# A vision block with a mixture of experts on one core: part two's routing weights by DMA through DRAM, shorter distances, another place for a table load

## The chip, the cores and the metric

One Trainium2 chip; the kernel runs on 1 of its cores. The metric is the device time in microseconds (us). Three runs of the kernel before gave 128.46, 128.46 and 128.81 us, median 128.46.

## The reference, cut to what matters

Sixteen images become 37 tokens each of width 192 (36 patches and a class token), so 592 tokens in all. One block with two post-normalised halves follows, and the result is 592 x 192.

```python
h = patches @ W_emb + b_emb; h = concat(cls, h) + pos
h = layernorm(h + attention(h))                    # 12 heads, causal, softmax
logits = h @ Wr + br                               # 8 experts
top_vals, top_idx = top_k(logits, 2); w = softmax(top_vals)
gu = minimum(h @ Wgu[e] + bgu[e], 7)               # for each expert e, gate and up 192 wide
gate, up = gu[:192], maximum(gu[192:], -7)
act = (up + 1) * gate * sigmoid(1.702 * gate)
down = act @ Wd[e] + bd[e]
out = layernorm(h + sum over the two chosen e of w[e] * down[e])
```

All eight experts are computed for every token here. The weight of an expert (zero where it isn't chosen) is multiplied into the inner activation, and so the sum over experts is done by one long accumulation.

## The kernel before, in words

Every engine has its program written out by hand, with semaphores between them. Fp32 matrices are split into a high and a low part, so each product takes three to five matmuls.

The experts are the part that the change touches. The 8 x 192 = 1536 inner columns are FT = 12 tiles of 128 rows. The tokens are two parts: part one is 256 tokens (token tiles 0 and 1), part two 336 tokens (token tiles 2, 3 and 4, the last with 80 rows). A pair (part, inner tile) is a unit u; units 0 to 11 are part one, 12 to 23 part two. A unit passes through these steps:

- PE `gate_up(u)` (L1141): ten matmuls (L1157) into two banks. It waits until DVE's `gates(u-2)` has emptied them.
- DVE `gates(u)` (L846): bias and clip from the banks to `gate` (L855) and `up` (L861).
- ACT Silu on `gate` (L588).
- PE `spreads(u)` (L1169): one matmul (L1180) of a 0/1 matrix `sel_sb` with the routing weights `route_st` (8 rows high part, 8 rows low part), so that each of the 128 inner rows gets its expert's weight for every token. ACT copies it to the ring `spread`, times 1/1.702 (L599).
- POOL `weighted(u)` (L413): `glu` = silu x spread (L420).
- DVE `hidden(u)` (L864): `hid` = max(up, -6) x glu (L873).
- ACT `hidden_hi(u)` (L573): rounds `hid` to the high part (L579).
- POOL `hidden_lo(u)` (L423): the low part (L429); for the last two units on DVE (L876, L882).
- PE `down(u)` (L1183): three matmuls (L1203) for each of the part's token tiles, accumulated over twelve units. The first unit of a part adds the bias (L1199), two matmuls for each tile.

Each engine runs one loop over steps u. Which unit a stage treats in step u is set by tuples (lag, first step, steps at which one more unit is taken): at lag 3, step u treats unit u-3, and each listed step shortens the lag by one from there on. Before, SPREAD has lag 3, HIDDEN and LO lag 4 and DOWN lag 6, and only at steps 22 to 24 SPREAD, HIDDEN and LO catch up. The loop has 30 steps: 24 with a `gate_up`, 6 with `down` only. In step 24 PE also adds the residual (L1243).

Around the loop: `choose(part, steps)` on DVE (L785) finds the two top experts from the router's logits; `shares(part)` on ACT (L458) turns their gap into two weights with Tanh; `share_out(part)` on DVE (L823) builds `route`; `routes(part)` on PE (L1160) transposes it; `route_rounded` on ACT and `route_rests` on DVE split it. For part one this happens ahead of the loop and in its first three steps, for part two in steps 8 to 12. The router's matmuls for part two (`router_logits(1, ...)`) stand in steps 5, 6 and 7. `deviations` (L442) takes square roots on ACT for the first normalisation. At the end, DVE's `sum_stats` and ACT's Sqrt (L605, L612) lead to `results` and the stores on SP. SP has nothing to issue between the last weights and the first store. ACT's table loads are placed automatically where the function set changes.

Of the kernel before, what the change touches and what calls it, by code (L numbers as in the profile page):

```python
# [21 lines left out]
F32 = mybir.dt.float32  # L22
# [7 lines left out]
P = 128  # L30
# [49 lines left out]
def part_range(part):  # L80

    a, b = PARTS[part]
    return a * P, min(b * P, TOKENS) - a * P


def build_program(nc, x_t, w_emb, small, w_qk, w_v, w_o, sel, w_experts, out):
    with ExitStack() as ctx:
        def sb(stack, name, shape, dt=F32):
            return stack.enter_context(nc.sbuf_tensor(name, shape, dt))
# [57 lines left out]
        with ExitStack() as att:  # L147
# [21 lines left out]
            prob_sum = sb(att, "prob_sum", [PAIR_TOKENS, 2, HEADS])  # L169
            prob_inv = sb(att, "prob_inv", [PAIR_TOKENS, 2, HEADS])  # L170
        NMAX = part_range(1)[1]
        GU_RING, RING = 7, 7
        gate = sb(ctx, "gate", [P, GU_RING, NMAX])
        up = sb(ctx, "up", [P, GU_RING, NMAX])
        silu = sb(ctx, "silu", [P, RING, NMAX])
        spread = sb(ctx, "spread", [P, RING, NMAX])
        glu = sb(ctx, "glu", [P, RING, NMAX])
        hid = sb(ctx, "hid", [P, RING, NMAX])
        hid_hi = sb(ctx, "hid_hi", [P, RING, NMAX], F32R)
# [40 lines left out]
        split_hi, split_done = sem("split_hi"), sem("split_done")  # L220
        wv_hi_done, wv_lo_done, sel_done = sem("wv_hi_done"), sem("wv_lo_done"), sem("sel_done")
        spread_ps, gate_ps, up_ps = sem("spread_ps"), sem("gate_ps"), sem("up_ps")
        spread_done, gate_done, up_done, silu_done = (
            sem(n) for n in ("spread_done", "gate_done", "up_done", "silu_done"))
        glu_done, hid_done, hid_lo_last = sem("glu_done"), sem("hid_done"), sem("hid_lo_last")
# [11 lines left out]
        UNITS = len(units)  # L237


        SPREAD = (3, 3, (22, 23))  # L240
        HIDDEN = (4, 4, (23, 24))
        LO = (4, 4, (23, 24))
        DOWN = (6, 6, ())

        def router_weights():
            return sm[:, COL["wr_a"][0]:COL["wr_b"][1]].rearrange("d (r e) -> d r e", r=2)
# [39 lines left out]
        GATE_BANK, UP_BANK = (0, 2), (1, 6)  # L286
        DOWN_BANK = (4, 4, 5, 7, 4)

        def spread_bank(u):

            return 7 if 3 <= u < FT and u % 2 else 3
# [20 lines left out]
        @block.sync  # L312
        def _(sp):
            sp.dma_start(we_raw[:, 0, :], w_emb[:, 0, :]).then_inc(we_first_in, 16)
            for c in range(CHUNKS):
                sp.dma_start(x_raw[:, c, :], x_t[:, c, :]).then_inc(x_in[c], 16)
                if c == 0:
                    sp.dma_start(we_raw[:, 1:, :], w_emb[:, 1:, :]).then_inc(we_in, 16)
            sp.dma_start(wqk_raw[:], w_qk).then_inc(wqk_in, 16)
            sp.dma_start(sm[:], small).then_inc(small_in, 16)  # L320
            sp.dma_start(wv_raw[:], w_v).then_inc(wv_in, 16)
            sp.dma_start(sel_raw[:], sel).then_inc(sel_in, 16)
            for k in range(PIECES):
                if k >= STAGES:
                    sp.wait_ge(split_done, k - STAGES + 1)
                sp.dma_start(stage[:, k % STAGES, :], w_experts[:, k // 2, k % 2 * PIECE:(k % 2 + 1) * PIECE])\
                    .then_inc(stage_in[k], 16)
                if k == STAGES - 1:
                    sp.dma_start(wo_sb[:], w_o).then_inc(wo_in, 16)

            def store(n, a, b):
                sp.dma_start(out[a * P:b * P, :].rearrange("(i t) d -> t i d", t=P), result[:, a:b, :])\
                    .then_inc(out_done[n], 16)

            sp.wait_ge(result_done, 2)
            store(0, 0, 2)
            sp.wait_ge(last_done, 1)
            sp.dma_start(out[(TILES - 1) * P:TOKENS, :], result[0:LAST, TILES - 1, :]).then_inc(out_done[1], 16)
            sp.wait_ge(result_done, 4)
            store(2, 2, 4)  # L340
            for n in range(3):
                sp.wait_ge(out_done[n], 16)
# [3 lines left out]
        def _(pool):  # L346
# [50 lines left out]
            for p in range(PAIRS):  # L397
# [10 lines left out]
                if p < PAIRS - 2:  # L408
                    split_lo(p + 2)
            for k in range(PAIRS, PIECES):  # L410
                split_lo(k)

            def weighted(u):  # L413
                n = part_range(units[u][0])[1]
                r = u % RING
                pool.wait_ge(silu_done, u + 1)
                pool.wait_ge(spread_done, u + 1)
                if u >= RING:
                    pool.wait_ge(hid_done, u - RING + 1)
                pool.tensor_tensor(glu[:, r, 0:n], silu[:, r, 0:n], spread[:, r, 0:n], ALU.mult)\  # L420
                    .then_inc(glu_done, 1)

            def hidden_lo(u):  # L423
# [17 lines left out]
        def _(act):  # L441
# [26 lines left out]
            def route_rounded(part):  # L468
                a, b = PARTS[part]
                act.wait_ge(route_ps, part + 1)  # L470
                act.activation(route_st[0:EXPERTS, a * P:b * P],
                               bank[ROUTER_BANK[part]][0:EXPERTS, 0:(b - a) * P],
                               ACT.Copy).then_inc(route_hi_done, 1)
# [93 lines left out]
            deviations(3)  # L567
            split_hi_piece(PIECES - 1)
            deviations(4)
            shares(0)  # L570


# [8 lines left out]
            for u in range(LAST_STEP):  # L581
                if u < UNITS:
                    part, t = units[u]
                    n = part_range(part)[1]
                    act.wait_ge(gate_done, u + 1)
                    if u >= RING:
                        act.wait_ge(glu_done, u - RING + 1)
                    act.activation(silu[:, u % RING, 0:n], gate[:, u % GU_RING, 0:n], ACT.Silu, scale=ALPHA)\  # L588
                        .then_inc(silu_done, 1)
                if u == 2:  # L590
                    route_rounded(0)
                if u == 12:
                    route_rounded(1)
                for v in due(u, SPREAD):
                    n = part_range(units[v][0])[1]
                    act.wait_ge(spread_ps, v + 1)
                    if v >= RING:
                        act.wait_ge(glu_done, v - RING + 1)
                    act.activation(spread[:, v % RING, 0:n], bank[spread_bank(v)][:, 0:n], ACT.Copy,  # L599
                                   scale=1.0 / ALPHA)\  # L600
                        .then_inc(spread_done, 1)
                for v in due(u, HIDDEN):
                    if v == UNITS - 2:
                        act.wait_ge(mv2_done, 2)
                        act.activation(std[:, 0:2], mv[:, 0:2, 1], ACT.Sqrt, bias=eps[:]).then_inc(std2_done, 1)  # L605
                    hidden_hi(v)
                if u == 3:
                    h1_rounded(1)
                if u == 9:
                    shares(1)  # L610
            act.wait_ge(mv2_done, TILES)
            act.activation(std[:, 2:TILES], mv[:, 2:TILES, 1], ACT.Sqrt, bias=eps[:]).then_inc(std2_done, 1)  # L612
# [8 lines left out]
        def _(dve):  # L621
# [308 lines left out]
            choose(0, [1])  # L930
            norm_stats(4)
            choose(0, [2])
            norm_apply(4)
            choose(0, [3, 4])
            for u in range(LAST_STEP):
                if u < UNITS:
                    gates(u)
                if u == 0:
                    share_out(0)
                if u == 2:  # L940
                    route_rests(0)
                if u == 4:
                    h1_rests(1)
                if u in (8, 9, 10):
                    choose(1, [(0, 2, 4)[u - 8]])
                for v in due(u, HIDDEN):
                    hidden(v)
                for v in due(u, LO):
                    if v >= UNITS - LO_ON_DVE:
                        hidden_lo(v)  # L950
                if u in (8, 9):
                    choose(1, [(1, 3)[u - 8]])
                if u == 10:
                    share_out(1)
                if u == 12:
                    route_rests(1)

                if u == FIRST_PART_DOWN:
                    sum_h1(0)
                    sum_h1(1)  # L960
                if u == FIRST_PART_DOWN + 2:
                    sum_stats(0, 1)
            results(0, (0, 1))
            sum_stats(2, 3, 4)
            dve.wait_ge(mv2_done, TILES)
            results(1, (2, 3))
# [3 lines left out]
        def _(pe):  # L970
# [265 lines left out]
            for u in range(LAST_STEP):  # L1236
                if u < UNITS:
                    gate_up(u)
                if u == UNITS:

                    for i in range(*PARTS[1]):
                        rows = LAST if i == TILES - 1 else P
                        pe.matmul(acc(i), ident[:, 0:rows], h1[:, i, :], start=False, stop=False,  # L1243
                                  skip_group_check=True)

                if u == 2:
                    turn_h1(1)
                    routes(0)
                for v in due(u, SPREAD)[:1]:
                    spreads(v)  # L1250
                if u in (5, 6, 7):
                    router_logits(1, (u - 3,))
                for v in due(u, DOWN):
                    down(v)
                for v in due(u, SPREAD)[1:]:
                    spreads(v)
                if u == 11:
                    routes(1)


_OUTS = [((TOKENS, D), "float32")]
# [100 lines left out]
```

## Time and profile before

| what | value |
|---|---|
| median of the runs | 128.46 us (128.46 to 128.81) |
| the profiled execution's own time | 128.37 us |
| its span, first to last instruction | 126.6 us |
| mean granted TensorE clock | 0.996 of full speed |
| busy: PE / DVE / POOL / ACT | 114.2 / 98.6 / 87.0 / 72.6 us |
| the chain that ended last, by engine | PE 58%, DVE 20%, issue 7%, ACT 4%, DMA 3%, POOL 3% |
| DMA queue, bytes in all | 8.66 MB, of which almost nothing after 55 us |

The span is shorter than the time: 1.8 us lie around it. A line of the profile names the source line, the engine, the tile written and those read, the shapes, and in brackets the idle time of the engine just before, with what ended it. PE's matmul durations overlap each other, so PE's pace is read from the starts or from the chain of waits.

### The profile page before, as it was taken

The numbers are of one execution on the slowest core, as the hardware profiler recorded it, in microseconds if no ns is written. First come the engines' busy times: TensorE is split into PE (matmuls) and PEld (weight loads), VectorE is DVE, ScalarE is ACT, GpSimd is POOL, SyncE is SP. The second block draws the span as 40 slices with busy tenths as digits, with TensorE's granted clock in tenths as the row PEclk, the third lists the DMA queues.
The fourth block names the chain that finished last, engine by engine and source line by source line (L and its number), as shares of the span: only waits on it lengthen the run. The fifth ranks groups of instructions, "written<-read, shape, count | busy, mean of one in ns | idle before, by whom it ended". The sixth has DMA issues, their size and how long they took to land.

```text
span 126.6 us, 2738 instructions
## 1 busy us (share of the span) xinstructions
PE 114.2 (90%) x955; PEld 107.0 (85%) x955; DVE 98.6 (78%) x244; ACT 72.6 (57%) x167; POOL 87.0 (69%) x93
## 2 busy tenths in 40 slices
PE   6888989999899999999799999899999999996740
PEld 2377978998899999899798999899999999995640
DVE  5989988979967388789979969986568484596771
ACT  4395837836666656877863645466546445568110
POOL 8799956992999857957025976575676577799400
PEclk9999999999999999999999999999999999999998
DMA  3999920016155443000000000000000000000012
GB/s 86 363 397 335 375 76 5 0 29 201 12 165 166 120 114 99 20 5 0 0 0 3 5 3 0 0 0 5 0 0 0 3 5 0 3 0 0 0 62 82
DMA packets 4160, 8.66 MB, mean 68 GB/s; under 512 B 443, under 2 KB 1419, under 8 KB 4147
## 3 DMA queue, kind: packets, MB, share of 16 engines
q1 hardware_dynamic: 4146, 8.50, 20.6%
q8 instruction: 7, 0.11, 0.4%
q14 instruction: 7, 0.05, 0.1%
HBM read 8.04 MB, written 0.45 MB: 67 GB/s over the span
## 4 chain that ended last, share of the span: by engine, by line
PE 58%; DVE 20%; issue 7%; ACT 4%; DMA 3%; POOL 3%; POOLq 1%; SPq 1%; DVEq 1%; ACTq 0%
PE bank L1157 22%; PE bank L1203 10%; PE bank L1019 4%; PE bank L1072 4%; PE bank L1056 4%; DMA we_raw<-w_emb 3%; DVE x_lo L636 3%; PE bank L1097 3%; PE bank L1083 2%; PE bank L1180 2%; POOL probs L403 1%; DVE shifted L725 1%; PE bank L1051 1%; DVE hid L873 1%; PE bank L1134 1%
## 5 line engine op out<-in xcount | busy, mean ns | idle before, releaser
L420 POOL TENSOR_TENSOR glu<-silu,spread 128x256 f32<-128x256 f32 (+1 forms) x24 | 21.3, 888 | 18.5 <-ACT spread L599 9.2
L391 POOL TENSOR_TENSOR experts_lo<-stage,experts_hi 128x704 fp32r<-128x704 f32 x12 | 20.1, 1684 | 1.6 <-ACT experts_hi L509 1.6
L429 POOL TENSOR_TENSOR hid_lo<-hid,hid_hi 128x256 fp32r<-128x256 f32 (+1 forms) x22 | 18.7, 852 | 1.7 <-ACT hid_hi L579 1.7
L855 DVE TENSOR_SCALAR gate<-bank,sm 128x256 f32<-128x256 f32 (+1 forms) x24 | 12.6, 523 | 8.7 <-PE bank L1157 8.4
L588 ACT ACTIVATE silu<-gate 128x256 f32<-128x256 f32 (+1 forms) x24 | 10.7, 450 | 14.1 <-DVE gate L855 14.1
L1203 PE MATMUL bank<-experts_hi,hid_hi 128*128 128x192 f32 (+1 forms) x60 | 16.2, 269 | 1.8 <-POOL hid_lo L429 1.8
L579 ACT ACTIVATE hid_hi<-hid 128x256 fp32r<-128x256 f32 (+1 forms) x24 | 10.8, 450 | 10.3 <-DVE hid L873 10.3
L1203 PE MATMUL bank<-experts_hi,hid_lo 128*128 128x192 f32 (+1 forms) x60 | 16.2, 270 | 0.0
L1203 PE MATMUL bank<-experts_lo,hid_hi 128*128 128x192 f32 (+1 forms) x60 | 16.2, 269 | 0.0
L1157 PE MATMUL bank<-h_ahi,experts_hi 128*128 128x256 f32 (+1 forms) x48 | 15.0, 313 | 0.8 <-DVE gate L855 0.8
L873 DVE SCALAR_TENSOR_TENSOR hid<-up,glu 128x256 f32<-128x256 f32 (+1 forms) x24 | 15.0, 635 | 0.0
L861 DVE TENSOR_SCALAR up<-bank,bu 128x256 f32<-128x256 f32 (+1 forms) x24 | 12.5, 522 | 2.8 <-PE bank L1157 2.4
L1157 PE MATMUL bank<-h_ahi,experts_lo 128*128 128x256 f32 (+1 forms) x48 | 14.3, 298 | 0.0
L1157 PE MATMUL bank<-h_bst,experts_lo 128*128 128x256 f32 (+1 forms) x48 | 14.3, 298 | 0.0
L1157 PE MATMUL bank<-h_bst,experts_hi 128*128 128x256 f32 (+1 forms) x48 | 14.3, 297 | 0.0
L1157 PE MATMUL bank<-h_alo,experts_hi 128*128 128x256 f32 (+1 forms) x48 | 14.3, 297 | 0.0
L1203 PEld LDWEIGHTS bank<-experts_hi,hid_hi 128*128 128x128 f32 (+1 forms) x60 | 10.9, 182 | 2.3 <-POOL hid_lo L429 2.2
L403 POOL TENSOR_TENSOR probs<-expd,prob_inv 74x444 f32<-74x444 f32 x8 | 7.4, 928 | 5.3 <-DVE prob_inv L732 2.8
L1203 PEld LDWEIGHTS bank<-experts_lo,hid_hi 128*128 128x128 f32 (+1 forms) x60 | 11.0, 183 | 0.0
L1203 PEld LDWEIGHTS bank<-experts_hi,hid_lo 128*128 128x128 f32 (+1 forms) x60 | 10.9, 182 | 0.0
L539 ACT ACTIVATE expd<-shifted 74x444 f32<-74x444 f32 x8 | 4.6, 574 | 10.1 <-DVE shifted L725 10.1
L599 ACT ACTIVATE spread<-bank 128x256 f32<-128x256 f32 (+1 forms) x24 | 9.6, 401 | 1.2 <-PE bank L1180 1.2
(166 smaller groups left out, 345.1 us busy)
## 6 DMA issues: line engine op xcount, KB each, us to landing
stage<-w_experts SPq DMA_DIRECT2D x12, 352.0 KB, 3.2
x_raw<-x_t SPq DMA_DIRECT2D x6, 296.0 KB, 5.2
we_raw<-w_emb SPq DMA_DIRECT2D x1, 480.0 KB, 4.3
wqk_raw<-w_qk SPq DMA_DIRECT2D x1, 384.0 KB, 6.3
out<-result SPq DMA_DIRECT2D x2, 192.0 KB, 2.0
sm<-small SPq DMA_DIRECT2D x1, 271.5 KB, 6.6
sel_raw<-sel SPq DMA_DIRECT2D x1, 240.0 KB
wv_raw<-w_v SPq DMA_DIRECT2D x1, 192.0 KB, 7.1
```

What stands on the lines that cost most here:

```text
L391: pool.tensor_tensor(experts_lo[:, lot, cols], stage[:, k % STAGES, :], experts_hi[:, lot, cols].bitcast(F32), ALU.subtract).then_inc(spli ...
L403: pool.tensor_tensor(probs[:, p % 2, :].rearrange("q (h k) -> q h k", h=HEADS), expd[:, p % 2, :].rearrange("q (h k) -> q h k", h=HEADS), ...
L420: pool.tensor_tensor(glu[:, r, 0:n], silu[:, r, 0:n], spread[:, r, 0:n], ALU.mult)\
L429: pool.tensor_tensor(hid_lo[:, r, 0:n], hid[:, r, 0:n], hid_hi[:, r, 0:n].bitcast(F32), ALU.subtract).then_inc(hid_lo_done, 1)
L579: act.activation(hid_hi[:, r, 0:n], hid[:, r, 0:n], ACT.Copy).then_inc(hid_hi_done, 1)
L588: act.activation(silu[:, u % RING, 0:n], gate[:, u % GU_RING, 0:n], ACT.Silu, scale=ALPHA)\
L599: act.activation(spread[:, v % RING, 0:n], bank[spread_bank(v)][:, 0:n], ACT.Copy, scale=1.0 / ALPHA)\
L855: dve.tensor_scalar(gate[:, r, 0:n], bank[GATE_BANK[u % 2]][:, 0:n], sm[:, COL["bg"][0] + t:COL["bg"][0] + t + 1], LIMIT, ALU.add, ALU.min)\
L861: dve.tensor_scalar(up[:, r, 0:n], bank[UP_BANK[u % 2]][:, 0:n], bu1[:, t:t + 1], LIMIT + 1.0, ALU.add, ALU.min).then_inc(up_done, 1)
L873: dve.scalar_tensor_tensor(out=hid[:, r, 0:n], in0=up[:, u % GU_RING, 0:n], scalar=1.0 - LIMIT, in1=glu[:, r, 0:n], op0=ALU.max, op1=ALU.m ...
L1157: mm = pe.matmul(ps, wt[:, lot, w], h[:, t0:t0 + n], start=(k == 0), stop=(k == 4))
L1203: mm = pe.matmul(acc(i), h[:, u % RING, cols], wt[:, t // TL, down_weights(t)], start=False, stop=(t == FT - 1 and k == 2), skip_group_che ...
```

## The change: what it does

1. Part two's routing weights no longer pass through PE and ACT. After `routes(1)`, ACT copies the 8 x 336 transposed weights (times 1/1.702) to `route_w`; SP writes them to a DRAM tensor, waits for it, and issues 16 DMAs that read them back, each row broadcast over the partitions of its expert's inner rows, into twelve tiles of `spread`. The ring grows from 7 to 12 slots; tiles 0 to 4 use new slots, tiles 5 to 11 the old ones once part one's twelve products are made. Twelve `spreads` and twelve ACT copies go.
2. Distances shrink in part two, from step 15: by step 19 `hidden(u-1)` is in step u, by step 18 `weighted(u)`, by step 20 `hidden_lo(u-1)`, by step 22 `down(u-3)`. The loop has 27 steps.
3. A Silu on one element stands ahead of `shares(0)`. The first Sqrt of the second normalisation moves from among the last units to step 20, `results(0, ...)` to step 22.
4. DVE's `gates(0)` moves ahead of `norm_apply(4)`; part two's router matmuls, `choose`, `share_out` and `routes` move one step later, `routes(1)` to right behind `gate_up(12)`. POOL's last piece of the weights' low part waits for `choose(0, [2])`.

```diff
+        SPREAD_MORE = 5
+        route_w = sb(ctx, "route_w", [EXPERTS, NMAX])
+        route_dram = nc.dram_tensor("route_dram", (EXPERTS, NMAX), F32, kind="Internal").ap()
-        spread = sb(ctx, "spread", [P, RING, NMAX])
+        spread = sb(ctx, "spread", [P, RING + SPREAD_MORE, NMAX])
...
-        SPREAD = (3, 3, (22, 23))
-        HIDDEN = (4, 4, (23, 24))
-        LO = (4, 4, (23, 24))
-        DOWN = (6, 6, ())
+        SPREAD = (3, 3, (15, 17, 18))
+        HIDDEN = (4, 4, (15, 17, 19))
+        LO = (4, 4, (16, 18, 20))
+        DOWN = (6, 6, (18, 20, 22))
...
+            sp.wait_ge(route_w_done, 1)
+            sp.dma_start(route_dram, route_w[:]).then_inc(route_out, 16)
+            sp.wait_ge(route_out, 16)
+            for t in range(FT):
+                if t == SPREAD_MORE:
+                    sp.wait_ge(glu_done, FT)
+                for e, p0, p1 in owners(t):
+                    sp.dma_start(spread[p0:p1, spread_slot(FT + t), :],
+                                 route_dram[e:e + 1, :].broadcast_to([p1 - p0, NMAX])).then_inc(spread_in[t], 16)
...
             for k in range(PAIRS, PIECES):
+                if k == PIECES - 1:
+                    pool.wait_ge(router, 5)
                 split_lo(k)
...
-                pool.wait_ge(spread_done, u + 1)
+                if u < FT:
+                    pool.wait_ge(spread_done, u + 1)
+                else:
+                    pool.wait_ge(spread_in[u - FT], 16 * len(owners(u - FT)))
...
                 act.wait_ge(route_ps, part + 1)
+                if part == 1:
+                    act.activation(route_w[:], bank[ROUTER_BANK[part]][0:EXPERTS, 0:NMAX], ACT.Copy,
+                                   scale=1.0 / ALPHA).then_inc(route_w_done, 1)
...
             deviations(4)
+            act.activation(warm[:], eps[:], ACT.Silu).then_inc(warm_done, 1)
             shares(0)
...
-                if u == 12:
-                    route_rounded(1)
                 for v in due(u, SPREAD):
+                    if v >= FT:
+                        continue
...
                 for v in due(u, HIDDEN):
-                    if v == UNITS - 2:
-                        act.wait_ge(mv2_done, 2)
-                        act.activation(std[:, 0:2], mv[:, 0:2, 1], ACT.Sqrt, bias=eps[:]).then_inc(std2_done, 1)
                     hidden_hi(v)
+                if u == 12:
+                    route_rounded(1)
+                if u == FIRST_PART_DOWN + 3:
+                    act.wait_ge(mv2_done, 2)
+                    act.activation(std[:, 0:2], mv[:, 0:2, 1], ACT.Sqrt, bias=eps[:]).then_inc(std2_done, 1)
...
-                if u == 9:
+                if u == 10:
                     shares(1)
...
             choose(0, [2])
+            gates(0)
             norm_apply(4)
             choose(0, [3, 4])
             for u in range(LAST_STEP):
-                if u < UNITS:
+                if 0 < u < UNITS:
                     gates(u)
...
-                if u in (8, 9, 10):
-                    choose(1, [(0, 2, 4)[u - 8]])
+                if u in (9, 10, 11):
+                    choose(1, [(0, 2, 4)[u - 9]])
...
-                if u in (8, 9):
-                    choose(1, [(1, 3)[u - 8]])
-                if u == 10:
+                if u in (9, 10):
+                    choose(1, [(1, 3)[u - 9]])
+                if u == 11:
                     share_out(1)
-                if u == 12:
+                if u == 13:
                     route_rests(1)
...
-            results(0, (0, 1))
+                if u == FIRST_PART_DOWN + 5:
+                    results(0, (0, 1))
...
+                if u == 12:
+                    routes(1)
                 for v in due(u, SPREAD)[:1]:
-                    spreads(v)
-                if u in (5, 6, 7):
-                    router_logits(1, (u - 3,))
+                    if v < FT:
+                        spreads(v)
+                if u in (6, 7, 8):
+                    router_logits(1, (u - 4,))
...
-                if u == 11:
-                    routes(1)
```

FIRST_PART_DOWN is 17 in both kernels.

## Rows read from the trace of the kernel before

**Rows 1.** Busy time by stretch; columns: PE, PEld, DVE, ACT, POOL, then clock, DMA.
```profile
57.50:70.60 13.10, 12.01 (x101) 11.60 (x100) 12.05 (x38) 8.97 (x23) 5.33 (x7) 1.00 0.00 1
97.50:111.24 13.74, 13.74 (x108) 13.74 (x107) 8.37 (x19) 6.71 (x17) 9.34 (x12) 1.00 0.01 2
111.24:121.70 10.46, 8.65 (x73) 7.95 (x71) 8.07 (x13) 5.26 (x11) 7.36 (x7) 1.00 0.00 0
```

**Rows 2.** Timeline of PE: the matmuls that came after idle time.
```profile
60.89 0.36 PE L1157 MATMUL bank<-h_ahi,experts_hi 128*128 128x256 f32 x1 [0.78 <-DVE gate L855]
67.38 0.25 PE L1134 MATMUL bank<-wr_sb,h_ahi 128*128 128x16 f32 x1 [0.31 <-DVE h_bst L757]
81.26 0.49 PE L1165 MATMUL bank<-sm,route 128*8 128x128 f32 x3 [0.37 <-DVE route L835]
115.54 0.36 PE L1203 MATMUL bank<-experts_hi,hid_hi 128*128 128x192 f32 x1 [1.00 <-POOL hid_lo L429]
118.65 0.36 PE L1203 MATMUL bank<-experts_hi,hid_hi 128*128 128x192 f32 x1 [0.81 <-POOL hid_lo L429]
```

**Rows 3.** The chain of waits in order of time: start, us, what.
```profile
69.25 0.23 PE bank L1134 x3
...
78.49 0.47 DVE up L861
...
80.61 0.61 DVE route L835
...
85.73 0.65 PE bank L1203 x6
...
105.83 0.15 PE bank L1180
105.98 0.92 PE bank L1203 x9
106.90 1.55 PE bank L1157 x10
...
112.40 1.21 DVE hid L873
```

**Rows 4.** Timeline of DVE around the start of the loop.
```profile
58.50 0.90 DVE L810 TENSOR_TENSOR gap<-top 128x2 f32<-128x2 f32 x1
...
63.63 0.41 DVE L841 TENSOR_TENSOR route_st<-bank,route_st 8x256 fp32r<-8x256 f32 x1 [0.55 <-ACT route_st L471]
```

**Rows 5.** Timeline of ACT: two table loads and the last Sqrt.
```profile
58.67 1.28 ACT L462 ACT_TABLE_LOAD   x1
...
60.52 1.28 ACT L588 ACT_TABLE_LOAD   x1
...
122.36 0.30 ACT L612 ACTIVATE std<-mv,eps 128x3 f32<-128x3 f32 x1 [2.88 <-DVE mv L905]
```

**Rows 6.** Timeline of POOL.
```profile
56.04 3.34 POOL L391 TENSOR_TENSOR experts_lo<-stage,experts_hi 128x704 fp32r<-128x704 f32 x2 [1.31 <-ACT experts_hi L509]
...
89.42 0.73 POOL L429 TENSOR_TENSOR hid_lo<-hid,hid_hi 128x256 fp32r<-128x256 f32 x1
...
104.03 0.97 POOL L420 TENSOR_TENSOR glu<-silu,spread 128x336 f32<-128x336 f32 x1 [0.80 <-PE bank L1203]
104.96 0.91 POOL L429 TENSOR_TENSOR hid_lo<-hid,hid_hi 128x336 fp32r<-128x336 f32 x1
...
112.07 2.30 POOL L420 TENSOR_TENSOR glu<-silu,spread 128x336 f32<-128x336 f32 x2
```

**Rows 7.** DMA: bandwidth in the 40 slices; issues with KB each and us to landing.
```profile
GB/s 86 363 397 335 375 76 5 0 29 201 12 165 166 120 114 99 20 5 0 0 0 3 5 3 0 0 0 5 0 0 0 3 5 0 3 0 0 0 62 82
...
x_raw<-x_t SPq DMA_DIRECT2D x6, 296.0 KB, 5.2
...
out<-result SPq DMA_DIRECT2D x1, 60.0 KB, 1.6
```

**Rows 8.** Timeline of SP's queue: the first four pieces of the weights.
```profile
6.82 1.91 SPq L326 DMA_DIRECT2D stage<-w_experts  x4
```

More of the change, by code:

```diff
@@ L222, in build_program @@
         spread_ps, gate_ps, up_ps = sem("spread_ps"), sem("gate_ps"), sem("up_ps")
+        route_w_done, route_out = sem("route_w_done"), sem("route_out")
+        spread_in = [sem(f"spread_in{t}") for t in range(FT)]
         spread_done, gate_done, up_done, silu_done = (
@@ L287, in build_program, with spread_slot, owners @@
         DOWN_BANK = (4, 4, 5, 7, 4)
+        def spread_slot(u):
+            part, t = units[u]
+            if part == 0:
+                return u % RING
+            return RING + t if t < SPREAD_MORE else t - SPREAD_MORE
+        def owners(t):
+            cuts = sorted({t * P, (t + 1) * P} | {c for c in range(0, FT * P, INNER) if t * P < c < (t + 1) * P})
+            return [(c0 // INNER, c0 - t * P, c1 - t * P) for c0, c1 in zip(cuts, cuts[1:])]
         def spread_bank(u):
@@ L416, in weighted @@
                 pool.wait_ge(silu_done, u + 1)
-                pool.wait_ge(spread_done, u + 1)
+                if u < FT:
+                    pool.wait_ge(spread_done, u + 1)
+                else:
+                    pool.wait_ge(spread_in[u - FT], 16 * len(owners(u - FT)))
                 if u >= RING:
                     pool.wait_ge(hid_done, u - RING + 1)
-                pool.tensor_tensor(glu[:, r, 0:n], silu[:, r, 0:n], spread[:, r, 0:n], ALU.mult)\
+                pool.tensor_tensor(glu[:, r, 0:n], silu[:, r, 0:n], spread[:, spread_slot(u), 0:n], ALU.mult)\
                     .then_inc(glu_done, 1)
@@ L1255, in _ @@
                 for v in due(u, SPREAD)[1:]:
-                    spreads(v)
-                if u == 11:
-                    routes(1)
+                    if v < FT:
+                        spreads(v)
 _OUTS = [((TOKENS, D), "float32")]
```

## The prediction, made before the changed kernel ran

> **What bounds the kernel now.** I read the stretches first, then PE's idle times, then the chain of waits, then the other engines' timelines around what ended those idle times. The stretches say that in the middle of part two PE is busy all the time: 13.74 of 13.74 us from 97.50 on, while DVE has 8.37 and POOL 9.34 [rows 1]. Between 111.24, where the last gate_up is through, and 121.70 it is busy 8.65 of 10.46, and at the start of the loop (57.50 to 70.60) 12.01 of 13.10 [rows 1]. PE's timeline puts its idle time in five places: 0.78 us for gates(0), 0.31 for the rests of h1, 0.37 for route, and 1.00 and 0.81 for hid_lo in the tail [rows 2]. So the expert loop is bound by PE's own work in the middle, by DVE's chain at the start and by the way through DVE, ACT and POOL at the end. A full step of part two is 0.15 for the spread matmul, 0.92 for a down and 1.55 for a gate_up, which sums to 2.62 us; a down of part one is 0.65 [rows 3].
>
> **Part one of the change: spreads off PE.** Twelve matmuls go from PE at 0.15 us of the chain each [rows 3], 1.8 us. Nine of them stand in the stretch in which PE never waits, where the gain is whole unless another engine becomes the bound; the other three stand in the tail, where PE waits for POOL, and count only if that wait goes too (next part). I take -1.8; the bounds are -1.3 and -1.8. ACT's twelve copies were beside PE's work and give nothing by themselves.
>
> The price is the way of the DMAs. After routes(1), ACT makes route_w behind silu(12), a spread copy and hidden_hi(8), some 2 us after the transposes, at about 85.5. SP was empty there, so nothing queues behind it but the stores of the end. The write is 10.5 KB; the nearest row is a store of 60 KB, 1.6 us to landing [rows 7], so it lands by 87.7 with its issue and the wait. The reads take one issue each at 1.91/4 = 0.48 us [rows 8], one or two for a tile. Tile 0 should land some 2 us after its issue, at about 90, the others at one per 0.5 to 1.0 us. A tile is 172 KB; at the 335 to 397 GB/s of the slices in which transfers were queued [rows 7] that is 0.5 us, so issue is the bound. Tiles 5 to 11 wait for POOL's twelfth product and have several steps to land. POOL can take unit 12 once hidden_lo(10) is through, before at 89.42 + 0.73 = 90.15 [rows 6], here about half a us later. So tile 0 arrives just in time: I cost it at nothing, and at up to 1 us if it is late, because POOL has little slack later (below).
>
> **Part two: the distances.** They add no work and take none. They take downs out of the tail: before, down(17) to down(23) stand behind gate_up(23), here down(20) to down(23). That only pays where PE waits in the tail, 1.00 and 0.81 us and 0.1 in small gaps, 1.9 us [rows 2]. What takes their place: PE's own tail behind gate_up(23) is down(20), the residual (six matmuls; nine take 0.92, so 0.6, and 0.2 more for fp32 that isn't split, an estimate), down(21) and down(22), so down(23) can start at +3.6 us. Unit 23's way beside it is silu at +0.35, glu to about +1.35, hid, hid_hi, lo on DVE, half a us each with the hand-overs, and in DVE's order hidden(23) stands behind hidden_lo(22), which itself waits for hid_hi(22). With POOL on time this comes to +3.7, with POOL half a us to one us late to +4.6. So the new wait is 0.1 to 1.0 us; I take 0.5.
>
> Is POOL on time? It needs 0.97 + 0.91 us for a unit [rows 6], while PE needs 2.47 (0.92 + 1.55). From unit 12 on POOL has 12 products and 10 rests up to glu(23), with lo(11) of part one 23 operations, near 21.5 us alone. Where DVE's hid runs beside POOL the two lengthen each other: two products took 2.30 instead of 1.94 [rows 6], and a hid beside them took 1.21 [rows 3]. With one such meeting for each unit (0.2 us) POOL needs 23.9 us. PE's stretch from the start of step 15 to the end of gate_up(23) is nine gate_ups (14.0), three downs of part one (2.0), eight of part two (7.4) and six bias matmuls (0.6 at the pace of nine in 0.92) [rows 3], 23.9 us, and POOL starts unit 12 about 1.5 us into it and may end 1.35 behind it. The two agree to a few tenths. That is why I put half a us in the tail and not nothing.
>
> The Trainium skill (SBUF — State Buffer, section "SBUF: two separate sides") says that DVE instructions with two SBUF inputs and GpSimd's share a port pair as an exclusive lock, and the loser blocks for the whole instruction. The hid of 1.21 us beside POOL's pair [rows 3, 6] agrees with it. If every POOL operation met a hid or another such operation, its price would be the one of the first rival.
>
> **Part three: tables.** Before, the load ahead of Tanh (1.28) and the one ahead of Silu (1.28) both stand between the last deviations and silu(0) [rows 5]; after, one, since part two's Tanh ran between Silus with no load. silu(0) comes about 1.0 us sooner, but its reader, glu(0), waits for the spread anyway, so the gain is nothing; bounds 0 and -0.3. Two more loads come at step 20 (Sqrt, then back to Silu), 2.85 us with the Sqrt. They delay silu(21) by about 1.1 us; behind it stand a step of slack before hid(21) and two before down(21), so nothing; if that slack is gone, +1. The last Sqrt now needs its load again, but loads start ahead of the wait of their instruction (the one at 58.67 started before the gap that the Tanh waits for was written), and ACT was idle 2.88 us before that Sqrt [rows 5]: 1.28 fits.
>
> **Part four: the start of the loop.** With POOL's last piece held back, the gap no longer takes 0.90 us beside POOL's 3.34 us pair [rows 4, 6], and gates(0) comes before norm_apply(4). gate_up(2) then starts with no wait: PE has 0.78 more, and 0.31 more with the router's matmuls one step later [rows 2]. But PE's next partner is DVE: it does the same operations in another order, busy 12.05 of 13.10 us [rows 1], and route_rests(0) had already waited 0.55 for ACT [rows 4], which waits for silu(2) and so for gates(2). Working DVE's order through, gates(1) moves up by 0.28, and so do gates(2), route_rests(0), hid(0) and down(0). PE gains 0.3 up to down(0), and gives 0.23 back for the router matmuls that now stand behind it [rows 3]. I take -0.1; the bounds are -1.1 (all of both waits) and +0.2.
>
> Part two's routing, one step later: DVE took from the end of gates(10), 78.96, to the end of route, 81.22, which is 2.26 us [rows 3]. Here this chain starts after gates(11), about 0.8 us after gate_up(11) is through (PE ran dry at 80.89, a spread and a down of 0.65 earlier is 80.1), and ends at about 83.1. PE gets to routes(1) after spread, down (0.65) and gate_up(12) (1.55) at about 82.4. It waits 0.7 to 0.8 instead of 0.37 [rows 2]. I take +0.4; the bounds are -0.4 (no wait) and +0.8.
>
> **The sum.** -1.8 (spreads) - 1.9 (waits in the tail) + 0.5 (the new one) - 0.1 (start) + 0.4 (routes) = -2.9 us. The profiled execution took 128.37 us, its span 126.6; that is 125.5, with a span near 123.7. The median shown is 128.46, 0.1 above this execution, which changes nothing.
>
> **The rivals.**
>
> *POOL becomes the bound.* If each of the 23 POOL operations takes the 1.15 us of the pair at 112.07 [rows 6], POOL needs 26.5 us instead of 23.9, and glu(23) ends 2.7 us behind its place; less the slack at the end, down(23) starts 2.1 behind PE's own tail, 1.6 more than my half. That gives 127.1. For it: the two engines meet all the time once the distances are short. Against: DVE has only one such operation for a unit.
>
> *The start gains in full.* PE keeps 1.1 us of its waits and routes(1) costs nothing more: -0.1 becomes -1.1 and +0.4 becomes 0, 124.1. Against it stands DVE's 12.05 of 13.10.
>
> *The tiles come too late, and the kernel is slower.* x_raw's pieces took 5.2 us for 296 KB [rows 7]; if broadcast reads did not overlap at all and went at that pace, a tile of 172 KB would take 3.0 us, and twelve from 87.7 on would end at 124, where glu(23) is wanted at about 113.5 here: the time would be near 136. It decides at 2.4 us a tile, where the last lands 2.9 us late and all is given back. Against it are the slices at over 335 GB/s, in which those same pieces were queued [rows 7].
>
> *The stages bind each other.* With lags of one, a stall of DVE (hidden waiting for glu in the same step, table loads on ACT) reaches gates and so gate_up, which has two banks' slack. If each of the seven steps that take a unit more costs PE 0.4 us, 2.8 us are gone: 128.3, no change.
>
> **How the numbers follow.** Forecast 0.57; POOL the bound 0.18; the start in full 0.10; tiles late 0.08; stages binding 0.07. Predicted time 125.5. Its own range is 124.7 to 126.4. The range for 8 in 10 takes in the start's gain below and POOL above: 124.1 to 127.7. What a measurement of this kernel can tell from no change is about 0.3%, 0.4 us. Forecast, full start and POOL are faster (0.85) less a little for their own spread; of the binding half is no change and a quarter slower; the late tiles are slower. Faster 0.84, same 0.06, slower 0.10.
>
> **What would show it.** In the profile after: no L1180-like matmul in part two and a step of gate_up plus down at 2.47 us with PE never idle from step 13 to gate_up(23) (first term). PE's wait in front of the last downs at 0 to 1 us, named after DVE's hid_lo (second and third). POOL's first product of part two waiting on ACT or nothing, not on a DMA (tiles in time); tiles landing about 2 us after issue. routes(1) with 0.7 to 0.8 us of wait. gate_up(2) with none, but a wait of about half a us at the first spread. Three table loads after the loop starts, with PE not idle behind them. The prediction is wrong in its root if PE shows waits for gates in steps 15 to 23, or if POOL waits for a DMA for more than 1 us.

## The result, and the profile after

The changed kernel took 126.32 us (median of 4, 126.30 to 126.99) against 128.46 us: 2.14 us less, ratio 0.9833 with a 95% interval of 0.9803 to 0.9863. Forecast were 125.5 us with a range of 124.1 to 127.7. Direction and range held; the gain is three quarters of the 2.9 us that the sum gave. Ratios here leave out executions more than 1.5% above a kernel's fastest, while medians are over all of them, so for a kernel whose executions spread widely the ratio flatters it and the median has to be read beside it.

The page of after, its second part (40 slices) and its DMA issues:

```profile
span 124.5 us, 2710 instructions
PE   6959989999899999999998999979999699999830
PEclk9999999999999999999999999999999999999995
...
spread<-route_dram SPq DMA_DIRECT2D x8, 168.0 KB, 4.0
```

Where before had five waits of PE in the loop [rows 2], the timeline of PE in after shows six, with the idle time in brackets:

```profile
63.61 0.38 PE L1220 MATMUL bank<-route_st,sel_sb 128*128 128x256 f32 x1 [0.29 <-DVE route_st L879]
68.59 0.36 PE L1239 MATMUL bank<-bd_hi,route_st 128*128 128x192 f32 x1 [0.47 <-POOL hid_lo L461]
82.78 0.49 PE L1205 MATMUL bank<-sm,route 128*8 128x128 f32 x3 [0.77 <-DVE route L873]
98.94 0.32 PE L1239 MATMUL bank<-bd_hi,route_st 128*80 128x192 f32 x1 [0.97 <-DVE y L926]
...
117.02 0.36 PE L1243 MATMUL bank<-experts_hi,hid_hi 128*128 128x192 f32 x1 [0.31 <-DVE hid_lo L920]
...
118.50 0.36 PE L1243 MATMUL bank<-experts_hi,hid_hi 128*128 128x192 f32 x1 [0.29 <-DVE hid_lo L920]
```

They sum to 3.10 us, those of before to 3.27. So the waits were exchanged, not removed: in these two executions the gain is about the 1.8 us of spread matmuls. The wait in the middle, 0.97 us for `y`, stood in no term of the prediction. The chain of waits of after shows the steps of part two without their 0.15 (against [rows 3]), and what came before the new wait:

```profile
95.92 1.21 POOL glu L452
...
98.28 0.62 DVE y L926 x2
98.90 0.04 issue
98.94 0.41 PE bank L1239 x2
99.35 1.20 PE bank L1243 x12
...
102.11 0.92 PE bank L1243 x9
103.03 1.56 PE bank L1197 x10
```

DVE's timeline around it: the second hid of step 17 sat idle 0.82 us for POOL's product and took 1.21 us beside POOL, and only behind it stand the two sums that PE's bias for the last token tile waits for.

```profile
97.14 1.21 DVE L911 SCALAR_TENSOR_TENSOR hid<-up,glu 128x336 f32<-128x336 f32 x1 [0.82 <-POOL glu L452]
98.28 0.61 DVE L926 TENSOR_TENSOR y<-bank,h 128x192 f32<-128x192 f32 x2
...
112.80 1.66 DVE L959 TENSOR_SCALAR result<-y,mv,rstd 128x192 f32<-128x192 f32 x2
114.38 0.55 DVE L893 TENSOR_SCALAR gate<-bank,sm 128x336 f32<-128x336 f32 x1
```

The last two lines are the tail. The two operations of results(0) take 1.66 us beside POOL. gates(23) starts behind them at 114.38, though gate_up(23) was through at 113.73. ACT's timeline shows the two table loads ahead of silu(21), and POOL's its wait for silu(23), which waits for gates(23):

```profile
107.06 1.28 ACT L644 ACT_TABLE_LOAD   x1
...
108.67 1.28 ACT L624 ACT_TABLE_LOAD   x1
109.97 0.48 ACT L624 ACTIVATE silu<-gate 128x336 f32<-128x336 f32 x1
...
114.97 0.48 ACT L624 ACTIVATE silu<-gate 128x336 f32<-128x336 f32 x1 [1.76 <-DVE gate L893]
...
115.53 1.07 POOL L452 TENSOR_TENSOR glu<-silu,spread 128x336 f32<-128x336 f32 x1 [1.19 <-ACT silu L624]
```

### The profile page after: what moved, and what is told of

The parts are those of the page before. It is cut to its first block, busy times and chain, and to the rows that moved or that the text cites. A ratio compares the mean times of both kernels' runs of the same rounds, so it can differ in the third digit from the quotient of the medians.

```text
span 124.5 us, 2710 instructions
## 1 busy us (share of the span) xinstructions
PE 112.2 (90%) x943; PEld 104.9 (84%) x943; DVE 99.7 (80%) x244; ACT 69.9 (56%) x158; POOL 88.6 (71%) x93
## 4 chain that ended last, share of the span: by engine, by line
PE 41%; DVE 19%; DMA 10%; issue 8%; POOL 7%; SPq 5%; ACT 5%; DVEq 1%; POOLq 0%
PE bank L1197 10%; PE bank L1243 7%; DMA wv_raw<-w_v 6%; PE bank L1059 4%; PE bank L1112 4%; PE bank L1096 4%; POOL hid_lo L461 3%; DMA spread<-route_dram 3%; PE bank L1137 3%; POOL glu L452 2%; PE bank L1123 2%; SPq L333 2%; DVE gate L893 2%; SPq L355 2%; DVE up L899 2%
## 5 line engine op out<-in xcount | busy, mean ns | idle before, releaser
L452 POOL TENSOR_TENSOR glu<-silu,spread 128x256 f32<-128x256 f32 (+1 forms) x24 | 22.1, 924 | 14.5 <-ACT spread L635 7.1
L911 DVE SCALAR_TENSOR_TENSOR hid<-up,glu 128x256 f32<-128x256 f32 (+1 forms) x24 | 16.5, 692 | 1.2 <-POOL glu L452 1.2
L544 ACT ACTIVATE experts_hi<-stage 128x704 fp32r<-128x704 f32 x12 | 9.3, 780 | 0.0
```

The source lines that it names most:

```text
L544: act.activation(experts_hi[:, lot, cols], stage[:, k % STAGES, :], ACT.Copy).then_inc(split_hi, 1)
L911: dve.scalar_tensor_tensor(out=hid[:, r, 0:n], in0=up[:, u % GU_RING, 0:n], scalar=1.0 - LIMIT, in1=glu[:, r, 0:n], op0=ALU.max, op1=ALU.m ...
```

## The experiments

All are timed against the kernel before on the same chip. Line numbers are those of each kernel.

**The distances of before, all else as changed.** The four tuples are set back; the Sqrt at step 20 and results(0) at step 22 stay.

```diff
-        SPREAD = (3, 3, (15, 17, 18))
-        HIDDEN = (4, 4, (15, 17, 19))
-        LO = (4, 4, (16, 18, 20))
-        DOWN = (6, 6, (18, 20, 22))
+        SPREAD = (3, 3, (22, 23))
+        HIDDEN = (4, 4, (23, 24))
+        LO = (4, 4, (23, 24))
+        DOWN = (6, 6, ())
```

> The changed kernel with the four distance tuples of the kernel before (SPREAD, HIDDEN, LO, DOWN), all else as changed. Theory (spreads off PE pay 1.8 us of work, the distances only exchange waits: they take 1.9 us out of the tail and bring 1.0 us in front of the bias of down(12) and 0.6 us in the tail): the bias wait of 1.0 goes, the tail waits come back at 1.5 to 1.9 us, about 127.0 us. Rival (the whole gain comes from the spreads, the distances bring nothing): 126.3. Rival (without short distances nothing is gained, the tail is bound by POOL whose products no longer wait for spreads but whose order is old): 128.4.

Measured: median 130.37 us, executions from 128.68 to 131.79, ratio 1.0078 (1.0043 to 1.0113), slower than before. All expectations missed, though the best two executions come within 0.3 us of the last rival's 128.4. PE's timeline, and busy time by stretch (PE, PEld, DVE, ACT, POOL, then granted clock):

```profile
115.97 0.36 PE L1243 MATMUL bank<-experts_hi,hid_hi 128*128 128x192 f32 x1 [2.20 <-POOL hid_lo L461]
...
112.30:115.90 3.60, 1.18 (x9) 0.99 (x9) 3.60 (x4) 1.45 (x3) 3.60 (x5) 1.00 0.05 16
115.90:120.00 4.10, 4.03 (x22) 3.76 (x23) 2.19 (x4) 1.01 (x3) 3.15 (x4) 0.62 0.00 0
120.00:124.00 4.00, 4.00 (x24) 4.00 (x24) 0.84 (x2) 1.24 (x1) 0.00 (x0) 0.54 0.00 0
```

PE was busy 1.18 of 3.60 us, and then the granted clock was 0.62 and 0.54, close to the lower level of 1.2 GHz. The down matmuls in the last stretch took 1.6 times as long: 24 in 4.00 us, where nine take 0.92 at full clock. By and large the executions follow their mean clock: 128.68 us at 0.983, 129.33 at 0.971, 130.31 at 0.962, 131.72 at 0.954 (131.05 at 0.967 and 130.96 at 0.952 fall out of the order).

**The same with PE kept busy.** Nine matmuls of zeros stand ahead of down(19).

```diff
+                if u == UNITS + 1:
+                    for _ in range(9):
+                        pe.matmul(bank[3][:, :], zeros_bf[:, 0:P], zeros_bf[:], start=True, stop=True)
                 for v in due(u, DOWN):
                     down(v)
```

> The run with the old distances and the spreads by DMA, with nine matmuls of zeros (128x512 bf16, into a bank that nothing reads) put in front of down(19), where PE waited 2.20 us before the granted clock fell to 0.54. Theory (the idle stretch in the tail costs mostly through the clock: the downs behind it ran at half speed): the granted clock stays near 1.00 to the end and the time falls to 126.7 to 127.3 us although PE does more. Rival (the waits themselves are the cost, the clock follows them by chance): 129 to 131 us as without the matmuls.

Measured: 128.67 us (128.31 to 129.41), ratio 1.0017 (0.9999 to 1.0035). Its windows in the tail:

```profile
109.00:116.00 7.00, 6.37 (x42) 4.74 (x42) 6.91 (x8) 2.25 (x6) 7.00 (x8) 1.00 0.09 28
116.00:122.00 6.00, 4.97 (x44) 4.46 (x43) 3.05 (x6) 2.19 (x3) 2.67 (x3) 1.00 0.00 0
```

The clock stayed at 1.00, and of the spread of 3.1 us 1.1 was left although PE does more. So through the clock the idle stretch cost 1.7 us in the median and 2.4 us in the longest execution. But the rest didn't fall to 127: at full clock this kernel is where before is. So the first run's figure of 127.0 failed at full clock too, and the next run says why.

**The DMA alone, with the Sqrt and results where they were.** Distances, first Sqrt and results(0) as before; DMA and the start's edits as changed.

```diff
-                if u == FIRST_PART_DOWN + 3:
+                    if v == UNITS - 2:
                         act.wait_ge(mv2_done, 2)
                         act.activation(std[:, 0:2], mv[:, 0:2, 1], ACT.Sqrt, bias=eps[:]).then_inc(std2_done, 1)
...
-                if u == FIRST_PART_DOWN + 5:
-                    results(0, (0, 1))
+            results(0, (0, 1))
```

> The changed kernel with the distances of the kernel before, and also with the first Sqrt and results(0) where they stood before (among the last units and behind the loop); so against the kernel start_alone only the way of part two's spreads differs. Theory (with long distances the tail is bound by the way through POOL, ACT and DVE, and the 1.8 us that PE saves become waits in front of the last downs, long enough for the clock to fall in some executions): 127.6 to 128.5 us at full clock, waits in the tail above 2 us, granted clock below 1 in the tail of some. Rival (the run with old distances was slow only through results and table loads in steps 20 and 22): 126.5 to 127.0.

Measured: 127.01 us (126.81 to 129.76), ratio 0.9892 (0.9857 to 0.9927). The rival holds for the size: with the old distances the early Sqrt and results together cost some 1.7 us at full clock (128.67 against 127.01; which of the two, no run tells), and that is what hid the gain in the two runs above. The waits are those of the theory, above 2 us in sum:

```profile
114.07 0.36 PE L1242 MATMUL bank<-experts_hi,hid_hi 128*128 128x192 f32 x1 [1.27 <-POOL hid_lo L461]
...
117.18 0.36 PE L1242 MATMUL bank<-experts_hi,hid_hi 128*128 128x192 f32 x1 [0.81 <-POOL hid_lo L461]
```

**The start's edits alone**, on the kernel before: the one-element Silu, gates(0) early, POOL's piece held, part two's routing one step later.

> The kernel before with only the edits of the loop's start and of part two's routing: the Silu on one element ahead of shares(0), gates(0) ahead of norm_apply(4), POOL's last piece held back, router matmuls, choose, share_out and routes(1) one step later. Spreads stay on PE, distances as before. Theory (what PE gains at the start it pays back at the first spread, at down(0) and at routes(1); in the changed kernel gate_up(15) starts at 88.52 against 88.53): 128.2 to 128.6 us, no change. Rival (the start gains about 0.4 us that routes(1) hides in the changed kernel): 128.0.

Measured: 128.53 us, ratio 1.001 (0.9989 to 1.0031). The theory holds. PE's timeline has the same three waits as after, and then before's in the tail:

```profile
82.81 0.49 PE L1169 MATMUL bank<-sm,route 128*8 128x128 f32 x3 [0.78 <-DVE route L838]
...
115.55 0.36 PE L1207 MATMUL bank<-experts_hi,hid_hi 128*128 128x192 f32 x1 [0.99 <-POOL hid_lo L431]
```

Between this kernel and the one before it in this list only the way of the spreads differs: 128.53 to 127.01, so the DMA is worth 1.5 us, and by the intervals of the two ratios 1.0 to 2.0. Of the 1.8 us of matmuls 0.3 came back as a longer wait in the tail (1.27 us in place of 0.99).

**The distances alone**, on the kernel before: the four new tuples, spreads on PE and ACT, the Sqrt among the last units, results(0) behind the loop.

> The kernel before with the four new distance tuples alone; the spreads of part two stay on PE and ACT. Theory: the tail waits of 1.9 us fall to about 0.6 to 1.0, the bias wait of about 1.0 us comes, spreads stay: 128.0 to 128.5 us. Rival (the distances were the gain): 127.0 or less. Rival (with spreads on PE at lag 0 the products wait for PE's in-order spread and ACT's copy, so POOL and DVE stall more): 129 or more.

Measured: 128.20 us, ratio 0.9979 (0.9957 to 1.0002). The theory holds: alone they bring 0.2 us, which isn't clear of nothing. The bias wait appears here too, smaller, and the tail's waits are those of after:

```profile
99.84 0.32 PE L1199 MATMUL bank<-bd_hi,route_st 128*80 128x192 f32 x1 [0.56 <-DVE y L888]
...
118.83 0.36 PE L1203 MATMUL bank<-experts_hi,hid_hi 128*128 128x192 f32 x1 [0.29 <-DVE hid_lo L882]
```

**No square root in the middle.**

```diff
                 if u == FIRST_PART_DOWN + 3:
                     act.wait_ge(mv2_done, 2)
-                    act.activation(std[:, 0:2], mv[:, 0:2, 1], ACT.Sqrt, bias=eps[:]).then_inc(std2_done, 1)
+                    act.activation(std[:, 0:2], mv[:, 0:2, 1], ACT.Copy).then_inc(std2_done, 1)
```

> The changed kernel with the Sqrt at step 20 made a Copy, which leaves out that square root (the first two token tiles are normalised with the variance in its place) and so its two table loads in the middle of part two. Theory (the loads made silu(21) 2.1 us late, glu(21), hid(21), results and gates(23) follow, and the tail waits 0.6 us and starts late): 0.5 to 1.0 us faster than the changed kernel, 125.3 to 125.8. Rival (the loads are covered, POOL and its port bind the tail): 126.2 to 126.4.

Measured: 126.27 us, ratio 0.9841 (0.9816 to 0.9866), as after. My theory fell. With silu(21) no longer late, results(0) moved to 111.68, still 1.66 us long, and gates(23) started at 113.26, 1.1 us sooner. But then DVE's hid(22) at 114.48 took 1.21 us beside POOL's last product instead of 0.49, and the tail ended 0.2 us sooner in the profiled execution, in the median not at all:

```profile
111.68 1.66 DVE L959 TENSOR_SCALAR result<-y,mv,rstd 128x192 f32<-128x192 f32 x2
113.26 0.55 DVE L893 TENSOR_SCALAR gate<-bank,sm 128x336 f32<-128x336 f32 x1
...
114.48 1.21 DVE L911 SCALAR_TENSOR_TENSOR hid<-up,glu 128x336 f32<-128x336 f32 x1
```

**sum_h1 first.**

```diff
+                if u == FIRST_PART_DOWN:
+                    sum_h1(0)
+                    sum_h1(1)
                 for v in due(u, HIDDEN):
                     hidden(v)
```

> The changed kernel with sum_h1(0) and sum_h1(1) of step 17 ahead of that step's two hidden on DVE. Theory (PE's 0.97 us wait at the bias of the last token tile comes from DVE's sums standing behind a hid that waits for POOL's glu): the wait goes and PE gets 0.9 us ahead at step 18; what of it reaches the end depends on POOL and DVE in the tail: 125.4 to 126.0 us. Rival (the tail is bound by POOL's sequence, so PE only waits there instead): 126.3.

Measured: 125.50 us (125.47 to 125.63), ratio 0.9772 (0.9758 to 0.9785), 0.8 us faster than after. The wait at the bias is gone and nothing comes in its place until the tail, where a wait of 0.31 us has become one of 0.68. That shows the cause of the missed term.

```profile
116.20 0.36 PE L1243 MATMUL bank<-experts_hi,hid_hi 128*128 128x192 f32 x1 [0.68 <-DVE hid_lo L920]
```

**Also results(0) behind the loop.**

```diff
-                if u == FIRST_PART_DOWN + 5:
-                    results(0, (0, 1))
+            results(0, (0, 1))
```

> The changed kernel with sum_h1 ahead of the hidden of step 17, as in the run before, and with results(0) moved from step 22 on DVE to behind the loop, as in the kernel before. Theory (the two result operations took 0.83 us each beside POOL and stand ahead of gates(23), which started 1.2 us after its bank was ready, so the whole tail follows them): gates(23) comes 1.0 us sooner; silu(21) is still late through the table loads; 124.4 to 124.9 us. Rival (the tables then bind the same chain, or results behind the loop delay the last statistics by the same amount): 125.3 to 125.5.

Measured: 124.51 us (124.37 to 124.78), ratio 0.9686 (0.9669 to 0.9704), another 1.0 us. Behind the wait for routes(1) at 83.15 PE shows none at all, and in the chain results(0) takes 0.67 us for both in place of 1.66, since POOL is silent by then:

```profile
116.34 0.51 DVE hid_lo L920
...
116.96 0.67 DVE result L959 x2
117.63 0.86 DVE stats L939 x3
```

**And no square root in the middle.** The edit of the Copy on this kernel.

> The run with sum_h1 first and results behind the loop (124.51 us), with the Sqrt at step 20 made a Copy, which leaves out that square root and its two table loads. Theory (the loads delay silu(21) by 2 us, but once results no longer stand ahead of gates(23), the slack of a step covers that): 124.3 to 124.6, no change. Rival (the loads hold the tail now): 123.5 to 124.0.

Measured: 124.94 us (124.82 to 125.15), ratio 0.9709 (0.9680 to 0.9739). That is not faster than 124.51, so the two loads cost nothing here either; without them hid(22) again meets a product (1.18 us) and a wait of 0.29 us returns.

**Part two's routing one step earlier**, on the changed kernel.

```diff
-                if u in (9, 10, 11):
-                    choose(1, [(0, 2, 4)[u - 9]])
+                if u in (8, 9, 10):
+                    choose(1, [(0, 2, 4)[u - 8]])
...
-                if u == 11:
+                if u == 10:
                     share_out(1)
...
-                if u in (6, 7, 8):
-                    router_logits(1, (u - 4,))
+                if u in (5, 6, 7):
+                    router_logits(1, (u - 3,))
```

> The changed kernel with part two's router matmuls in steps 5 to 7, its choose in 8 to 10, its shares on ACT in 9 and share_out in 10, as in the kernel before; routes(1) stays behind gate_up(12). Theory (the 0.77 us wait at routes(1) is DVE's chain standing one step too late): that wait goes, 0.3 may come back at step 5, so PE is 0.5 to 0.8 us earlier at step 13; whether it reaches the end depends on POOL, which starts unit 12 when its tile and its own order allow: 125.5 to 126.0 us. Rival (POOL binds steps 15 to 18, the gain is lost at the bias wait): 126.3.

Measured: median 128.0 us, executions from 125.76 to 129.30. The ratio, 0.9786 (0.9763 to 0.9809), stands on three of the eight; by the median the kernel is 1.7 us slower than the changed one. The best are at the theory's figure, the profiled one, the slowest, is not:

```profile
100.52 0.42 PE L1239 MATMUL bank<-bd_hi,route_st 128*80 128x192 f32 x1 [2.23 <-DVE y L926]
...
97.50:100.50 3.00, 0.79 (x8) 0.62 (x6) 2.18 (x5) 0.97 (x2) 3.00 (x4) 1.00 0.56 157
100.50:104.00 3.50, 3.48 (x17) 3.48 (x18) 1.43 (x3) 0.97 (x2) 3.50 (x5) 0.51 0.03 9
```

The wait at routes(1) went and that at the bias grew to 2.23 us. Behind it the granted clock was 0.51 for 3.5 us: twelve down matmuls took 2.24 us instead of 1.20. And POOL had waited 1.75 us for a tile, as the next run explains.

**The write to DRAM issued twice**, the reads after the second.

```diff
             sp.wait_ge(route_out, 16)
+            sp.dma_start(route_dram, route_w[:]).then_inc(route_out, 16)
+            sp.wait_ge(route_out, 32)
```

> The changed kernel with the write of route_w to DRAM issued twice, the second after the first has landed, so that all sixteen reads start about 1.4 us later. Theory (tile 0 arrives just in time, POOL's sequence in steps 15 to 17 sets the 0.97 us wait at the bias): glu(12) waits 0.5 to 1.5 us for its tile and the bias wait grows by as much, 127.0 to 128 us. Rival (the tiles have more than 1.4 us of slack): 126.3, no wait for a DMA.

Measured: median 128.47 us, executions from 127.06 to 129.16, ratio 0.9964 (0.9930 to 0.9998). The theory holds in direction, and both sizes came out above its ranges: 1.92 us of wait for the tile in the profiled execution, the slowest, and the median half a us above 128. POOL's timeline, PE's and SP's queue:

```profile
93.15 1.79 POOL L454 TENSOR_TENSOR glu<-silu,spread 128x336 f32<-128x336 f32 x2 [1.92 <-DMA spread<-route_dram]
...
101.78 0.32 PE L1241 MATMUL bank<-bd_hi,route_st 128*80 128x192 f32 x1 [2.24 <-DVE y L928]
...
85.89 0.30 SPq L349 DMA_DIRECT2D route_dram<-route_w  x1
87.26 0.29 SPq L351 DMA_DIRECT2D route_dram<-route_w  x1
89.71 8.86 SPq L357 DMA_DIRECT2D spread<-route_dram  x16
```

The first write took 1.37 us from issue to the next issue, the second, of the same bytes, 2.45. So the reads started 2.45 us late and not the 1.4 that was meant, and POOL waited 1.92 us of it: the tiles have some 0.5 us of slack. In after the write took 1.37 (84.82 to 86.19), in the run with early routing 2.79 (85.67 to 88.46) with 1.75 us of wait for the tile. Whether the first write varies from one execution to the next is not shown: it took 1.37 us in every profiled kernel but the two with early routing. That the best executions of those two reach the theories' figures speaks for it.

**All that helped, together**: sum_h1 first, results behind the loop, routing early.

> The same run (sum_h1 first, results behind the loop) with part two's routing one step earlier, as in the run whose wait moved to the bias. Theory (the 0.77 us at routes(1) goes, and with sum_h1 ahead of hidden the bias no longer waits for DVE): 123.8 to 124.2 us. Rival (POOL binds steps 15 to 18, PE waits for hid_lo there instead): 124.4 to 124.6.

Measured: executions from 123.75 to 125.55 us, median 124.56, ratio 0.9670 (0.9622 to 0.9718). At its best it is 0.6 us below the best of the kernel without the early routing, but its median is no better: in the profiled execution, one of the two slowest, the write took 2.98 us (85.07 to 88.05) and POOL waited 1.93 us for the tile. The steady kernel is the one with sum_h1 first and results behind the loop, 124.5 us, 1.8 us below the changed one.

## Why the prediction was right, and where it was not

**Spreads off PE: right.** Forecast -1.8 with a bound of -1.3; measured -1.5, give or take half a us, between the kernels that differ in this alone. With the old distances the tail kept two waits, 1.27 and 0.81 us, as the bound assumed.

**The tiles: in time, in part by luck.** "Tile 0 arrives just in time" was right in the profiled execution: glu(12) started at 90.12 straight behind hid_lo(10), with no wait. But the reads took 2.7 us to land at the least and 3.9 in the middle, where I had worked with 2, and the second issue on SP took 1.42 us where I had counted 0.48. What made up for it was luck, not part of the sum: route_w was ready 0.7 us sooner than I had put it, and the write landed after 1.36 us where I had allowed 2.2. What I didn't have is that this write can take 2.8 to 3.0 us.

**The distances: the mechanism right, one term missing.** The tail's waits fell from 1.81 to 0.60 us (forecast 0.5). But the step that failed is the one that had the distances add no wait ahead of the tail: the sum had no term for the wait of 0.97 us at the bias of the last token tile. I had POOL's and DVE's work of steps 15 to 18 in hand and asked only whether POOL would be in time for glu(23). I didn't ask who stands behind hid(15) on DVE when it waits for POOL: sum_h1, and behind that PE. Moving those two sums gave 0.8 us. With it the step "-1.9 + 0.5" becomes -1.9 + 0.5 + 1.0. Measured, the distances together with the early Sqrt and results(0) give 0.7 us on top of the DMA (127.01 to 126.32; the intervals allow 0.2 to 1.3), and the distances alone 0.2 us without it; no run has the DMA with the distances alone. The rival "the stages bind each other" named half of this mechanism, DVE's hidden waiting for glu in the same step. It had that stall reach PE through gates and gate_up, at seven steps; it reached PE through sum_h1 and the bias, at one.

**The tail's 0.5: right in size, wrong in cause, so luck.** I put it on POOL's pace and hidden_lo(22). But POOL waited 1.19 us for silu(23), which waited for gates(23), which stood behind results(0). I had cost results(0) at step 22 at nothing. It is 1.66 us beside POOL, and moving it brought 1.0 us once the bias wait was gone.

**Tables: right that they cost nothing**, though silu(21) was 2.1 us late and not 1.1. Two runs without the loads were not faster.

**The start: right in direction of each step, its gain too small.** gate_up(2) waits no more, the first spread waits 0.29, down(0) 0.47, routes(1) 0.77 (forecast 0.7 to 0.8). Together -0.1 and +0.4 were forecast, and 0.0 to 0.1 was measured. PE's timelines say which of the two was off. gate_up(9), the first with all of part two's router matmuls behind it in both kernels, starts 0.47 us sooner (before, then after):

```profile
74.86 0.30 PE L1157 MATMUL bank<-h_ahi,experts_hi 128*128 128x256 f32 x1
...
74.39 0.30 PE L1197 MATMUL bank<-h_ahi,experts_hi 128*128 128x256 f32 x1
```

So the start gained nearly 0.5 us and not 0.1, and routes(1) took it all back: gate_up(15) starts at 88.52 against 88.53.

The sum as measured is 0.1 (start and routes) - 1.5 (DMA) - 0.7 (distances, early Sqrt and results(0)), -2.1.

The Trainium skill's rule in the page SBUF — State Buffer ("SBUF: two separate sides"), that such operations of DVE and GpSimd lock each other out, did more than I gave it. A hid of part two is 0.49 us alone and up to 1.21 beside POOL. The pair of results(0), whose input is one SBUF tile and two scalars, took 1.66 us beside POOL and 0.67 behind the loop. The page counts DVE operations in a two-port mode among those that lock, which would fit this row; whether results(0) ran in such a mode, no run shows.

## What to carry to other kernels

When stages are drawn closer together, walk each in-order queue for the instruction that now waits inside a step, and price what stands behind it for a third engine; here two small sums and two small results, not the big operations, held 1.8 us. Work without a deadline, like results(0), is better placed behind the last operation that it would meet on another engine. Short distances bought little by themselves (0.2 us), but a wait of 2.2 us on PE could cost twice, since the downs behind it ran at half clock.

## What the runs showed of the hardware that I had not expected

PE's wait of 2.20 us with the old distances was followed by a granted clock of 0.54, and that of 2.23 us with early routing by 0.51 for 3.5 us, the lower level; yet in the run with two writes it was 1.00 from 101.80 to 112.00, behind a wait of 2.24 us. So whether it falls is not told by the length of that wait alone, and what tells it stays open. Keeping PE busy with matmuls of zeros kept it at 1.00 in the tail of the profiled execution. One small store to DRAM took 1.4 us to landing in nine profiled executions and 2.8 to 3.0 in two, both with early routing; the second of two in a row took 2.4. Of the DMAs that broadcast one DRAM row, the second, over 64 partitions, held its issuing queue for 1.42 us, and all sixteen took 9.75 us to issue.
